# Cross attention with 16-wide heads: where the softmax is divided, and how the last transposes use PSUM

## The edit

ScalarE's exponents also accumulate their sums. VectorE inverts the two sums of a unit, GpSimd multiplies the exponents by the inverse in place before they are transposed, and TensorE's products with ones, their sums' reciprocal and the multiplication behind them are gone; the heads are copied out as they are. The third chunk's transposes of two units go into one bank, and ScalarE copies both at once into a tile of their own. VectorE takes the first unit's inverse ahead of the two copies of transposed exponents and the second's behind them. The memory of the ones and their setting are dropped.

```diff
--- before.py
+++ after.py
@@ -1884,7 +1884,7 @@
 
 
     nc = k.nc
-    pe, act, dve, sp = nc.tensor, nc.scalar, nc.vector, nc.sync
+    pe, act, dve, pool, sp = nc.tensor, nc.scalar, nc.vector, nc.gpsimd, nc.sync
     HD, STRIP, SCALE, UNITS, CUNITS = 16, 32, 0.25, 8, 4
     N, QRING, KRING, TRING = B * UNITS, 4, 4, 6
     with k.stage() as s:
@@ -1903,15 +1903,16 @@
         q = s.ring("queries_by_parity", QRING, [P, 2, 2, GC], F32R)
         kT = s.ring("kT", KRING, [P, 2, S2 + 1], F32R)
         v = s.ring("values_by_parity", 2, [P, KC, D // STRIP, 2 * STRIP])
-        probs, pT = s.ring("probs", 4, [P, 2, S2]), s.ring("probsT", TRING, [P, KC, 2, T])
-        top, ones = s.ring("neg_max", 4, [P, 2]), s.sb("ones_by_parity", [P, 2, STRIP])
-        oT, inverse = s.ring("heads_outT", 2, [P, DC, T]), s.ring("inverse_sums", 2, [P, T])
+        probs, pT = s.ring("probs", 4, [P, 2, S2]), s.ring("probsT", TRING, [P, KC - 1, 2, T])
+        pT_tail = s.ring("probsT_tail", TRING // 2, [P, 2, 2, T])
+        top, sums = s.ring("neg_max", 4, [P, 2]), s.ring("sums", 4, [P, 2, 2])
+        oT = s.ring("heads_outT", 2, [P, DC, T])
         whole_loaded, ctx_loaded = [s.loaded() for _ in "kv"], s.loaded()
         w_hi, w_lo, ctx_hi, ctx_lo = (s.flag(n) for n in ("weight_hi_done", "weight_lo_done", "context_hi_done",
                                                           "context_lo_done"))
         k_hi, q_hi, q_lo, pad_set = s.flag("k_hi_done"), s.flag("q_hi_done"), s.flag("q_lo_done"), s.flag("context_pad_set")
         parity_set, v_zeroed, max_done = s.flag("parity_set"), s.flag("values_zeroed"), s.flag("neg_max_done")
-        ones_set, bo_added, inverse_done = (s.flag(n) for n in ("ones_set", "bo_added", "inverse_done"))
+        normalised, bo_added, inverse_done = (s.flag(n) for n in ("probs_normalised", "bo_added", "inverse_done"))
         one, two = Turns(k.singles), Turns(k.pairs)
 
         def heads_of(n):
@@ -1933,6 +1934,11 @@
                 values(b + 1, r - 2)
             if r == 5 and b + 2 < B:
                 context(b + 2)
+
+        def probsT(n, kc, i):
+
+            kn = KEY_CHUNKS[kc][1]
+            return pT[n % TRING][0:kn, kc, i, :] if kc < KC - 1 else pT_tail[n // 2 % (TRING // 2)][0:kn, n % 2, i, :]
 
         def last_of(n):
 
@@ -1993,36 +1999,40 @@
                 ins.then_inc(slot.full, 1)
 
             def transposes(n):
-                for half, kcs in enumerate((range(KC - 1), range(KC - 1, KC))):
-                    bank = one.claim(pe, ("pT", n, half))
-                    if half == 0:
-                        pe.wait_ge(*two.emptied(("scores", n)))
-                    for j, kc in enumerate(kcs):
-                        k0, kn = KEY_CHUNKS[kc]
+
+                for unit in (n, n + 1):
+                    bank = one.claim(pe, ("pT", unit, 0))
+                    pe.wait_ge(*normalised.at(unit + 1))
+                    for kc, (k0, kn) in enumerate(KEY_CHUNKS[:KC - 1]):
                         for i in range(2):
-                            ins = pe.transpose(bank.t[0:kn, (2 * j + i) * T:(2 * j + i + 1) * T],
-                                               probs[n % 4][0:T, i, k0:k0 + kn], k.ident[0:T, 0:T])
+                            ins = pe.transpose(bank.t[0:kn, (2 * kc + i) * T:(2 * kc + i + 1) * T],
+                                               probs[unit % 4][0:T, i, k0:k0 + kn], k.ident[0:T, 0:T])
                     ins.then_inc(bank.full, 1)
+                bank, (k0, kn) = one.claim(pe, ("pT", n, 1)), KEY_CHUNKS[KC - 1]
+                for unit in (n, n + 1):
+                    for i in range(2):
+                        at = (2 * (unit - n) + i) * T
+                        ins = pe.transpose(bank.t[0:kn, at:at + T], probs[unit % 4][0:T, i, k0:k0 + kn],
+                                           k.ident[0:T, 0:T])
+                ins.then_inc(bank.full, 1)
 
             def heads(chunk):
                 b, c, last = chunk // DC, chunk % DC, chunk * CUNITS + CUNITS - 1
                 bank = one.claim(pe, ("heads", chunk))
-                for half in range(2):
-                    pe.wait_ge(*one.emptied(("pT", last, half)))
+                pe.wait_ge(*one.emptied(("pT", last, 0)))
+                pe.wait_ge(*one.emptied(("pT", last - 1, 1)))
                 if c == 0:
                     pe.wait_ge(*v_zeroed.at(2))
-                    pe.wait_ge(*ones_set.at(3))
                     for kc in range(KC):
                         pe.wait_ge(*one.emptied(("v", b, kc)))
-                for col, weight in ((0, lambda kn, kc, j, e: v[b % 2][0:kn, kc, 4 * c + j, e * STRIP:(e + 1) * STRIP]),
-                                    (P, lambda kn, kc, j, e: ones[0:kn, e, :])):
-                    for e in range(2):
-                        for kc, (k0, kn) in enumerate(KEY_CHUNKS):
-                            for j in range(P // STRIP):
-                                n = chunk * CUNITS + e * 2 + j // 2
-                                ins = pe.matmul(bank.t[j * STRIP:(j + 1) * STRIP, col:col + T], weight(kn, kc, j, e),
-                                                pT[n % TRING][0:kn, kc, j % 2, :], start=(e == 0 and kc == 0),
-                                                stop=(e == 1 and kc == KC - 1))
+                for e in range(2):
+                    for kc, (k0, kn) in enumerate(KEY_CHUNKS):
+                        for j in range(P // STRIP):
+                            n = chunk * CUNITS + e * 2 + j // 2
+                            ins = pe.matmul(bank.t[j * STRIP:(j + 1) * STRIP, 0:T],
+                                            v[b % 2][0:kn, kc, 4 * c + j, e * STRIP:(e + 1) * STRIP],
+                                            probsT(n, kc, j % 2), start=(e == 0 and kc == 0),
+                                            stop=(e == 1 and kc == KC - 1))
                 ins.then_inc(bank.full, 1)
 
             def out(b):
@@ -2048,9 +2058,8 @@
                     ahead(n + i, queries, keys, values, lambda b: None)
                 if last_of(n - 3) >= 0:
                     out(last_of(n - 3))
-                for i in range(2):
-                    if 0 <= n - 2 < N:
-                        transposes(n - 2 + i)
+                if 0 <= n - 2 < N:
+                    transposes(n - 2)
 
         def scalar():
             def context(b):
@@ -2084,10 +2093,10 @@
                 S = two.tile(("scores", n))
                 act.wait_ge(*max_done.at(n + 1))
                 if n >= 4:
-                    act.wait_ge(*one.full(("pT", n - 4, 1)))
+                    act.wait_ge(*one.full(("pT", n // 2 * 2 - 4, 1)))
                 for i in range(2):
                     ins = act.activation(probs[n % 4][0:T, i, :], S[0:T, i, 0:S2], ACT.Exp, bias=top[n % 4][0:T, i:i + 1],
-                                         scale=1.0)
+                                         scale=1.0, accum_out=sums[n % 4][0:T, 0, i:i + 1])
                 ins.then_inc(two.free(("scores", n)), 1)
 
             def transposed(n):
@@ -2095,8 +2104,8 @@
                 act.wait_ge(*one.full(key))
                 if n >= TRING:
                     act.wait_ge(*one.full(("heads", (n - TRING) // CUNITS)))
-                act.activation(pT[n % TRING][0:kn, KC - 1], one.tile(key)[0:kn, 0:2 * T]
-                               .rearrange("p (i t) -> p i t", t=T), ACT.Copy).then_inc(one.free(key), 1)
+                act.activation(pT_tail[n // 2 % (TRING // 2)][0:kn], one.tile(key)[0:kn, 0:4 * T]
+                               .rearrange("p (u i t) -> p u i t", i=2, t=T), ACT.Copy).then_inc(one.free(key), 1)
 
             for i, (hi, lo) in enumerate((wk, wv)):
                 act.wait_ge(*whole_loaded[i].at(1))
@@ -2110,9 +2119,8 @@
                     if i == 0 and last_of(n - 5) >= 0:
                         k.nxt.scalar(last_of(n - 5))
                     ahead(n + i, queries, keys, lambda b, kc: None, context)
-                for i in range(2):
-                    if 0 <= n - 2 < N:
-                        transposed(n - 2 + i)
+                if 0 <= n - 2 < N:
+                    transposed(n - 2)
 
         def vector():
             def context(b):
@@ -2164,12 +2172,16 @@
                 dve.tensor_reduce(top[n % 4][0:T, :], two.tile(("scores", n))[0:T, :, 0:S2], AX.X, ALU.max, negate=True
                                   ).then_inc(max_done.tick(), 1)
 
+            def inverse(n):
+                dve.wait_ge(*two.emptied(("scores", n)))
+                dve.reciprocal(sums[n % 4][0:T, 1, :], sums[n % 4][0:T, 0, :]).then_inc(inverse_done.tick(), 1)
+
             def transposed(n):
                 key, kn = ("pT", n, 0), KEY_CHUNKS[0][1]
                 if n >= TRING:
                     dve.wait_ge(*one.full(("heads", (n - TRING) // CUNITS)))
                 dve.wait_ge(*one.full(key))
-                dve.tensor_copy(pT[n % TRING][0:kn, 0:KC - 1], one.tile(key)[0:kn, 0:2 * (KC - 1) * T]
 ```

(27 more changed lines are left out.)

## What the kernel has to compute

```python
x = x + _L2_xattn_ref(_layernorm(x, axis=-1), ctx_1024, ctx_1024, Wq, bq, Wk, bk, Wv, bv, Wo, bo)

def _L2_xattn_ref(q, k, v, Wq, bq, Wk, bk, Wv, bv, Wo, bo):   # q (16, 100, 256), k and v (16, 361, 256)
    D, H = 256, 16
    DK = D // H
    qh = (q @ Wq.T + bq).reshape(bs, -1, H, DK).transpose(0, 2, 1, 3)
    kh = (k @ Wk.T + bk).reshape(bs, -1, H, DK).transpose(0, 2, 1, 3)
    vh = (v @ Wv.T + bv).reshape(bs, -1, H, DK).transpose(0, 2, 1, 3)
    scores = jnp.einsum('bhqd,bhkd->bhqk', qh, kh) / math.sqrt(DK)
    attn = jax.nn.softmax(scores, axis=-1)
    out = jnp.einsum('bhqk,bhkd->bhqd', attn, vh)
    concat = out.transpose(0, 2, 1, 3).reshape(bs, -1, D)
    return concat @ Wo.T + bo
```

## The kernel as it stood

| what | before |
|---|---|
| median of three runs | 3803.58 us |
| the profiled execution's own time, its span | 3802.45 us, 3801.1 us |
| mean granted clock of TensorE, as a share | 0.892 |
| the block: first scores at, last products with ones at | 1873.0 us, 2285.1 us |
| busy from 1873 to 2286 us: TensorE, VectorE, ScalarE, GpSimd | 337.2, 287.9, 199.9, 3.0 us |

### Its profile

How to read it: one execution, slowest core, us unless ns; L and a number is a source line. 1 busy time by engine, 2 the same in 40 slices (tenths; PEclk the granted TensorE clock), 3 DMA queues, 4 the chain that set the end, 5 groups by cost and what they waited for, 6 DMA issues and landing times.

```text
span 3801.1 us, 67999 instructions
## 1 busy us (share of the span) xinstructions
PE 3043.1 (80%) x27044; PEld 2408.4 (63%) x27044; DVE 2043.5 (54%) x4881; ACT 1342.7 (35%) x3077; POOL 648.6 (17%) x512
## 2 busy tenths in 40 slices
PE   5998576887999997598688886945864869999996
PEld 3666465556888886355566674635862558788884
DVE  4567503555666666622476774552435655555554
ACT  1111022224444454411344442213531235555552
POOL 1333012001232322000000000032003003222232
PEclk9999688988999998698898887967986989999998
DMA  3000483001000000100100000032311010000000
GB/s 87 1 1 1 144 283 107 6 3 68 14 10 14 10 10 24 37 3 0 30 18 13 17 6 12 2 101 78 116 41 41 2 57 13 9 13 9 9 5 26
DMA packets 94295, 136.95 MB, mean 36 GB/s; under 512 B 15042, under 2 KB 72330, under 8 KB 93856
## 3 DMA queue, kind: packets, MB, share of 16 engines
q1 hardware_dynamic: 87840, 124.65, 10.4%
q0 software_dynamic: 6144, 7.96, 0.7%
HBM read 116.44 MB, written 18.02 MB: 35 GB/s over the span
## 4 chain that ended last, share of the span: by engine, by line
PE 62%; issue 13%; DVE 12%; ACT 5%; POOL 4%; DMA 3%; POOLq 1%; SPq 1%; ACTq 0%; DVEq 0%
PE bank L394 42%; PE bank L1628 4%; PE scores L1602 3%; PE scores L1225 3%; PE bank L1614 2%; PE bank L2023 2%; DVE neg_max L1278 1%; PE scores L1214 1%; PE bank L1254 1%; POOL L_expert_in L914 1%; POOL gathered L933 1%; DVE o L628 1%; PE scores L1991 1%; PE bank L1237 1%; POOL o L663 1%
## 5 line engine op out<-in xcount | busy, mean ns | idle before, releaser
L1876 POOL TENSOR_TENSOR probs<-probs,softmax_small 100x722 f32<-100x722 f32 x256 | 353.0, 1400 | 886.6 <-DVE softmax_small L1812 886.6
L394 PE MATMUL bank<-Wv_hi,context_hi_lo 128*128 128x512 f32 (+3 forms) x960 | 321.7, 383 | 44.5 <-DVE context_hi_lo L1748 35.4
L394 PE MATMUL bank<-context_hi_lo,Wk_hi 128*128 128x362 f32 x1152 | 316.5, 356 | 3.7 <-DVE probsT L2172 3.7
L252 POOL TENSOR_TENSOR rstd<-rstd,minus_half 100x4 f32<-100x4 f32 x56 | 58.1, 1037 | 1328.9 <-DVE rstd L234 1328.5
L394 PEld LDWEIGHTS bank<-context_hi_lo,Wk_hi 128*128 128x128 f32 x1152 | 200.3, 189 | 44.4 <-DVE probsT L2172 4.7
L394 PEld LDWEIGHTS bank<-Wv_hi,context_hi_lo 128*128 128x128 f32 (+1 forms) x960 | 174.3, 186 | 81.9 <-issue 51.1
L1614 PE MATMUL bank<-ident,probs 100*128 100x100 f32 (+1 forms) x1536 | 173.0, 257 | 23.2 <-DVE kT L1771 12.6
L394 PE MATMUL bank<-context_hi_lo,Wk_lo 128*128 128x362 f32 x576 | 188.9, 328 | 0.0
L1614 PEld LDWEIGHTS bank<-ident,probs 100*128 100x128 f32 (+1 forms) x1536 | 158.3, 152 | 47.5 <-DVE kT L1771 16.0
L322 PE MATMUL bank<-ident,xn 100*128 100x100 f32 x384 | 58.1, 312 | 161.5 <-ACT xn L259 95.7
L1717 ACT ACTIVATE probs<-probs,softmax_small 100x361 f32<-100x361 f32 x256 | 150.6, 591 | 101.5 <-DVE softmax_small L1801 101.5
(11 more groups left out here) (391 smaller groups left out, 7208.7 us busy)
## 6 DMA issues: line engine op xcount, KB each, us to landing
w<-in_L_ffn_W SPq DMA_DIRECT2D x32, 1024.0 KB, 10.1
contextT<-in_ctxT SPq DMA_DIRECT2D x64, 361.0 KB, 3.0
w<-in_L_ffn_moe_w SPq DMA_DIRECT2D x16, 1024.0 KB, 9.8
L_expert_in<-zero SPq DMA_DIRECT2D x8, 500.0 KB
expert_in<-L_expert_in SPq DMA_DIRECT2D x8, 500.0 KB
L_expert_out<-expert_out SPq DMA_DIRECT2D x8, 500.0 KB
L_xattn_Wq<-in_L_xattn_Wq SPq DMA_DIRECT2D x2, 1024.0 KB
L_xattn_Wo<-in_L_xattn_Wo SPq DMA_DIRECT2D x2, 1024.0 KB
```

Source lines behind the costliest of these rows:

```text
L394: ins = pe.matmul(out, lhsT, rhs, start=(i == 0), stop=(i == len(pairs) - 1))
L1876: pool.tensor_tensor(p, p, inv.unsqueeze(2).broadcast_to([T, 2, S2]), ALU.mult).then_inc(normalised.tick(), 1)
```

## Timing with the edit

Change in run time: -0.35%.

The changed kernel takes 3788.15 us (median of 13 runs, 3779.55 to 3797.18) against 3801.01 us of the kernel before beside it: a ratio of 0.9965, 95% interval 0.9955 to 0.9975. It is faster by about 13 us, not by the 43 us forecast. The profiled execution took 3794.20 us, 6 us above its median.

The account below looks back on a forecast made before the run. In the 16-wide cross attention, TensorE was taken as busy 84%, the rest a ring of short waits. Terms -52 - 5 - 12 + 13 + 10 + 3 = -43 us from 3801 gave 3760 us, range 3735 to 3788.

Parts of the forecast that it names:

- products with ones: End of each of 32 head chunks on TensorE: removal counted in full, 52 us, plus 5 of 25 us of VectorE's reciprocal.
- The reads of the accumulator: After each exponent on ScalarE, 203 ns: half hidden, 26 us added, about half of it on the ring, 13 us.
- busy share of 84%: 16-wide cross attention, about 415 of 3801 us: TensorE said to be busy 84% of the time, the rest short waits.
- The shared bank: Last transposes claim one bank per two units, no longer four claims behind the keys; 12 us gained of 44.0 us waited.
- The inverses and GpSimd's division: Added per unit: a 153 ns reciprocal, 10 us counted, and GpSimd's 1.39 us division, 3 us counted where it is late.
- The strongest way to the other side: VectorE's waits for exponents and GpSimd's 1.39 us in series ahead of transposes, 64 x 1.6 us: about 3820 us; slower 0.06.

## Looking back

### Why the direction was right and the size was not

The kernel became 13 us faster because TensorE no longer does 48 us of products with ones, which by themselves shorten the block by 39.4 us; it did not become 43 us faster because the block is held by a ring of waits, a chain of steps that release one another from pass to pass, and the change lengthened this ring and did not open it. In each pass that makes keys, ScalarE's four exponents, ScalarE's part of the keys, VectorE's part of the keys, the copies of transposed probabilities and the heads (the products of probabilities and values) stand behind one another. The reads of the accumulator made the four exponents 2.29 us long in place of 1.93. TensorE's wait in this ring did not shrink: it was 44.0 us ahead of the last transposes and 10.5 us ahead of the heads, and is 53.5 us ahead of the heads alone, and TensorE is idle 77 us in the block against 78 before. Its other work took 34 us longer (324.4 us, against 338.3 - 48.3 = 290.0 us before), at a granted clock, the share of its full clock of 2.4 GHz, of 0.83 in place of 0.89. With VectorE's keys moved behind the copies, the heads' wait for the copies and the keys' bank fell to 16.9 us, the clock was 0.89 again, and the kernel took 3731.41 us against 3802.41 us of the kernel before beside it, 58 us below the changed kernel by these differences. The move was not tried in the kernel before, so not all of these 58 us need be the price of the change.

Point by point:

- The products with ones were counted in full, 52 us, and 5 of the 25 us of their reciprocal. This step failed. Taken out of the kernel before by themselves, with the reciprocal and the multiplication, they gave 38 us (ratio 0.9896, 0.9873 to 0.9920). The time of values and ones together on TensorE did fall by 47.7 us, close to the 52 us counted, but its other work took 15 us longer in that run at a granted clock of 0.87 in place of 0.89. (The block's busy share of 84% was misread as well: 337.2 of 413 us are 82%; nothing in the sum rests on it.)
- The granted clock was no term of the sum. It fell from 0.89 to 0.83 in the block: of its two levels, 1.2 GHz then holds for 2 x (1 - 0.83) x 401 = 136 us in place of 2 x (1 - 0.89) x 416 = 92 us. In the trace the drop comes behind many of TensorE's waits for the copies, though not all: 13 of the 32 chunks of heads ran at full speed. With eight products that nobody reads put into each of these waits the clock was 0.95, 27 of 32 chunks ran at full speed, the heads were busy 43.4 us in place of 55.3, and the block was 11.4 us shorter. The kernel took 3771.00 us, 18 us below the changed kernel, but what lies outside the block is not shown to be the clock's. The Trainium skill's page "TensorE: Matmul & The Clock Gate" (Part 1, What's actually happening) says that "the default state is throttled, and activity releases the throttle"; the runs agree, with a clock of 0.50 behind such a wait and a mean of 0.95 in place of 0.83 with the waits filled.
- The shared bank was counted as a gain of 12 us, since the last transposes waited 44.0 us for the keys. This step failed. The prediction had seen that the heads wait for copies behind the same keys, and still gave it 12 us. With separate banks put back the kernel took 3781.60 us against 3806.25 us of the kernel before beside it, some 12 us less than with sharing, uncertain by 8 us, and the block was 6.7 us shorter: the wait stood 34.4 us at the transposes and 13.1 us at the heads, against 53.5 us at the heads alone. So the sharing gave no gain and cost about 7 us in the block. Why one longer wait costs more than two shorter ones was not isolated.
- The reads of the accumulator were counted as half on the ring, 13 us. Without them the kernel was 23 us faster, 16.3 us of it in the block, where all 64 passes together had 64 x 0.36 = 23 us more of exponents. The cost of one read, 202 ns, had been read rightly, and so had the half that is hidden behind the next exponent; the share on the ring was mis-sized, some 70% in place of half.
- The inverses and GpSimd's division were counted as 13 us. Without the division, with the inverses kept, the kernel was 13 us faster, yet not for the reason given: the block gains 2.7 us, close to the 3 us counted, and its end 3.8 us, and 8.2 us come from an indirect DMA of GpSimd in the next block that took 4.77 in place of 12.94 us. The 10 us for the inverses were not tested; they take VectorE 156 ns each, close to the 153 ns counted. The strongest way to the other side, GpSimd's 1.39 us ahead of the transposes in every pass, did not come about: TensorE waited 8.4 us in all for GpSimd. The 3820 us named for it do not follow from its own terms: 64 x 1.6 = 102 us in place of the 3 us in the sum give some 3860 us.

By the length of the block the runs come near to adding up. The products, their reciprocal and the multiplication gave 403.6 - 364.2 = 39.4 us; the reads cost 16.3 us, the shared bank 6.7 us and the division 2.7 us, which leaves 13.7 us, and the changed kernel's block was 403.6 - 385.7 = 17.9 us shorter. These are single profiles, and the parts act on the same ring, so the 4 us left over are not explained. Outside the block the sum had no term at all, and there the changed kernel lost 2.0 us at the block's end and 8.2 us in the indirect DMA. By the times of whole kernels the same parts, 38 us less 23, 12 and 13 us, would leave it 10 us slower, and it is 13 us faster: each of these differences is uncertain by 8 us or more.

### What to carry to other kernels

Time taken off an engine that waits in a ring is not gained in full unless the ring gets shorter; here 48 us off TensorE made the block 17.9 us shorter. Before counting such time, follow what the next instruction behind the removed work waits for, and look at which list puts that late. Freeing a wait by giving up a bank did not help here, as what stood behind it waited for the same releaser. Where TensorE's waits grow, look at its granted clock in windows of a microsecond behind them, and count the work that runs at half speed there as part of the price.

### What the runs showed of the hardware

- More matmuls made the block faster: 256 products (512 matmuls in the trace) whose results nobody reads, put into TensorE's waits, raised the mean granted clock in the block from 0.83 to 0.95 and made the block 11.4 us shorter.
- A read of ScalarE's accumulator is an instruction of 202 ns that is partly hidden: it lengthens an exponent of 100x361 by (2.29 - 1.93) / 4 = 0.09 us.
- GpSimd's division of 100x722 took 1392 ns beside a busy VectorE and did not slow the row maxima, which read PSUM (898 ns in place of 902). It did slow VectorE's subtraction of the context's parts, with both inputs in SBUF: 0.91 us alone, and 1.25 to 1.92 us in the 14 cases that overlapped a division, with the keys moved behind the copies. In the changed kernel the two never overlapped.
- One of 32 indirect DMAs of the next block took 12.94 us in four of five profiles with the division on GpSimd, and 4.77 us in the three without. The cause is open.
